# The b product of the recurrence layer, issued by TensorE in step 3 of a unit in place of step 4

**Trace summary.** How to read it: one execution, slowest core, us unless ns; L and a number is a source line. 1 busy time by engine, 2 the same in 40 slices (tenths; PEclk the granted TensorE clock), 3 DMA queues, 4 the chain that set the end, 5 groups by cost and what they waited for, 6 DMA issues and landing times. The chain is left out here.

```text
span 1314.4 us, 19724 instructions
## 1 busy us (share of the span) xinstructions
PE 1033.0 (79%) x6240; PEld 735.3 (56%) x6240; DVE 1158.5 (88%) x1692; ACT 853.6 (65%) x1525; POOL 1103.0 (84%) x803
## 2 busy tenths in 40 slices
PE   5899999779577777877778777787777877775688
PEld 3666666657345555554555545555455554553466
DVE  4999999888279898898988989889898898989788
ACT  3544444377567766778667686676867768665395
POOL 5888878688188988989889898898988989879696
PEclk9999999979877888989889898898988989888889
DMA  4000000000131303113031130311303213030002
GB/s 179 1 1 0 0 0 0 0 1 1 50 150 75 137 1 138 65 74 137 1 138 67 72 137 1 138 72 66 137 1 137 79 60 137 2 137 1 1 33 97
DMA packets 17911, 82.98 MB, mean 63 GB/s; under 512 B 3872, under 2 KB 4640, under 8 KB 9504
## 3 DMA queue, kind: packets, MB, share of 16 engines
q1 hardware_dynamic: 17824, 81.90, 15.8%
HBM read 77.17 MB, written 4.72 MB: 62 GB/s over the span
## 5 line engine op out<-in xcount | busy, mean ns | idle before, releaser
L981 DVE TENSOR_TENSOR_SCAN mamba_states<-mamba_decay,mamba_states 128x512 f32<-128x512 f32 x512 | 591.2, 1205 | 45.9 <-ACT mamba_decay L1278 43.1
L923 POOL TENSOR_TENSOR mamba_states<-mamba_states,mamba_b_all 128x1024 f32<-128x1024 f32 x192 | 451.5, 2367 | 73.5 <-DVE mamba_states L981 73.4
L1278 ACT ACTIVATE mamba_decay<-mamba_delta,mamba_a_neg 128x510 f32<-128x510 f32 x512 | 345.4, 686 | 145.4 <-DVE mamba_states L981 145.1
L917 POOL TENSOR_TENSOR mamba_states<-mamba_dx,mamba_b_all 128x1024 f32<-128x1024 f32 x112 | 264.8, 2386 | 10.4 <-PE mamba_ps_st L1095 10.4
L1027 PE MATMUL mamba_ps_y<-ident,mamba_states 128*128 128x128 f32 x1536 | 209.3, 282 | 40.0 <-POOL mamba_states L923 40.0
L1027 PEld LDWEIGHTS mamba_ps_y<-ident,mamba_states 128*128 128x128 f32 x1536 | 174.1, 145 | 82.3 <-POOL mamba_states L923 54.3
L969 DVE TENSOR_TENSOR mamba_states<-mamba_ps_dx,mamba_b_all 128x1024 f32<-128x1024 f32 x144 | 173.4, 1204 | 3.1 <-ACT mamba_ps_dx L1259 3.1
L1095 PE MATMUL mamba_ps_st<-ident,mamba_states 128*128 128x128 f32 x512 | 87.6, 299 | 89.3 <-ACT mamba_lifted_st L1270 89.3
L625 PE MATMUL att_ps_sum<-att_kv,att_triangle 128*128 128x288 f32 x512 | 142.2, 410 | 18.0 <-POOL att_kv L495 17.2
L495 POOL TENSOR_TENSOR att_kv<-att_qk,att_v_one 128x1152 f32<-128x1152 f32 x64 | 137.7, 2172 | 9.0 <-DVE att_qk L538 7.7
L1095 PEld LDWEIGHTS mamba_ps_st<-ident,mamba_states 128*128 128x128 f32 x512 | 66.3, 155 | 105.6 <-issue 104.1
(11 more groups left out here) (135 smaller groups left out, 1803.1 us busy)
## 6 DMA issues: line engine op xcount, KB each, us to landing
mamba_b_all<-b_rows SPq DMA_DIRECT2D x64, 1024.0 KB, 8.3
mamba_b_diag<-b_rows SPq DMA_DIRECT2D x64, 64.0 KB, 9.7
out_x<-x_res SPq DMA_DIRECT2D x16, 256.0 KB, 2.0
x_res<-in_x SPq DMA_DIRECT2D x1, 3584.0 KB, 13.7
x_res<-in_x SPq DMA_DIRECT2D x1, 512.0 KB, 4.1
conv_w<-in_conv_w SPq DMA_DIRECT2D x1, 512.0 KB, 4.3
b_rows<-mamba_b_t SPq DMA_DIRECT2D x16, 32.0 KB, 1.6
w_in<-in_W_in SPq DMA_DIRECT2D x1, 256.0 KB, 9.5
```

The lines of the kernel that those rows point to most:

```text
L917: nc.gpsimd.tensor_tensor(pair(k), dx[:, u % 2, h, :].unsqueeze(1).broadcast_to([P, GS, UC]), b_all[:, u % 2, GS * j:GS * (j + 1), :], ALU ...
L923: nc.gpsimd.tensor_tensor(states[:, k % NSC], states[:, k % NSC], b_all[:, u % 2, GS * j:GS * (j + 1), :], ALU.mult).then_inc(read_out, 1)
L981: nc.vector.tensor_tensor_scan(flat, decay[:, n % ND].rearrange("p s t -> p (s t)"), flat, 0.0, ALU.mult, ALU.add).then_inc(scanned, 1)
L1278: nc.scalar.activation(decay[:, n % ND, :, 1:SEQ], seqs(delta[:, u % 2, h, :])[:, :, 1:SEQ], ACT.Exp, scale=a_neg[:, h, GS * j + g:GS * j ...
```

**Old kernel.**

- profiled execution: 1316.13 us, span 1314.4 us
- VectorE (DVE) busy: 1158.5 us, 88%
- GpSimd (POOL) busy: 1103.0 us, 84%
- TensorE (PE) matmuls busy: 1033.0 us, 79%
- ScalarE (ACT) busy: 853.6 us, 65%
- scans, L981: 512 x 1205 ns, 591.2 us
- reads on GpSimd, L923: 192 x 2367 ns, 451.5 us
- mean granted TensorE clock: 0.909 of full speed

**Task.**

```python
x = x + attention(layernorm(x))
x = x + ffn(layernorm(x))
x = x + recurrence(layernorm(x))     # below
x = x + ffn(layernorm(x))

def recurrence(x):
    xc, z = split(x @ W_in)                      # 256 channels each
    xc = silu(causal_conv(xc, conv_w) + conv_b)  # 4 taps, per channel
    B = (xc @ W_xproj)[..., 16:]                 # the b product: 16 values a position
    delta = softplus(xc @ W_dt + b_dt)
    A = -exp(A_log)
    s[t] = exp(delta[t] * A) * s[t-1] + (delta[t] * xc[t]) * B[t]
    y[t] = sum_n(s[t, n] * B[t, n]) + Dp * xc[t]
    return (y * silu(z)) @ W_out
```

**Change tried.** In PE's list, `b_matrix(u + 1)` is issued in step 3 of unit u, behind that step's `multiply` and ahead of that step's `lift`. Before, it was issued in step 4, behind `skip_term` and `multiply` and ahead of `dt_matrix(u + 1, 0)`. The lists of the other engines are as they were.

```diff
@@ -1158,7 +1158,7 @@
                         total(v, j)
                     if k == 0 and nxt:
                         conv(u + 1, 1, (2, 3))
-                    if k == 4 and nxt:
+                    if k == 3 and nxt:
                         b_matrix(u + 1)
                     if k == 4 and nxt:
                         dt_matrix(u + 1, 0)
```

**Forecast.** VectorE was taken to set the pace in the recurrence layer. About 2.1 us less waiting before its scans, times 15 units, gave 32 us, from 1316.4 to 1284.5 us; range 1277 to 1299.

**Outcome.** Faster: a run takes 2.8% less time than it did.

The kernel after takes 1278.78 us (median of 4 runs, 1277.42 to 1281.52), beside 1316.22 us for the kernel before. The ratio is 0.9716, with a 95% interval of 0.9698 to 0.9734: 37 us less. The profiled execution has a span of 1276.7 us, where the one of before had 1314.4 us, and the mean granted clock of TensorE is 0.921 where it was 0.909.

What follows compares the result with a forecast made beforehand.

Steps and rivals of the forecast that it cites:

- Two gaps of 2.43 us, of which about 2.1 go in each unit: VectorE's waits before two scans in steps 5 and 6, 1.35 and 1.08 us; about 2.1 us saved per unit.
- the case that the prediction had put second: The dt product runs slower in b's place, as b did at 2.63 us; about 1.5 us a unit remain, 1294 us.
- ScalarE is late because it stood 3.08 us in front of its copy of b: Ahead of the scans of steps 5 and 6: ScalarE's 3.08 us wait for PE's b product makes the decay factors late.
- Nothing behind the b product in TensorE's order is delayed: In step 3 the two b matmuls should end well before 708.99, inside PE's idle 4.47 us, delaying no later PE work.
- The way to the other side: b ahead of the lift delays lift, copy and decay some 0.3 us a unit, about 1321 us; chance of slower 0.03.
- GpSimd can follow: Over the 13 middle units GpSimd waits 57.9 us for VectorE's scans, some 4.5 us each, more than VectorE gains.

**Why the prediction came out near the measured time, and what it missed.**

The change puts two small matmuls (the b product) into a pause of TensorE in step 3, and takes them out of its list in step 4. It was predicted to save 32 us, for 1284.5 us; measured were 1278.8 us, 37 us less than before. The time lay inside the range, but the sum behind it gave all of the gain to the order of the work. TensorE's clock has a large share in it: 14 us when it comes on top of the new order, 27 us when it comes alone. That the forecast came so near is in part luck.

- **Main cause.** VectorE's scans of steps 5 and 6 wait for decay factors, these for ScalarE's copy of a lifted tile (transposed states), and this for TensorE's next lift, which makes that tile. From the lift of step 3 to that of step 4 TensorE took 6.94 us before and takes 3.63 us after. Two things shorten it. The b product no longer stands in between: with one of its two matmuls left out, so that the pause was only half filled and the clock low behind it in each unit, the kernel took 1293.0 us, 24 us less than before. And what stays in between runs at 2.4 GHz: with the b product left where it was, and a second, unneeded one put into the pause, the kernel took 1289.7 us, 27 us less, and the skip term (TensorE's product right behind the lift) took 1.06 us in each unit where it had taken about 1.75. Neither alone gives 37 us, and the two are not to be added up, since 24 and 27 are more than 37: both draw on the same idle time of VectorE, which was 45.9 us before the scans, and 9.7 us are left.

- **"Two gaps of 2.43 us, of which about 2.1 go in each unit": near in size, with a part of the reason missing.** In two units of three both gaps are gone, in the third 1.17 us are left, so 2.04 us go on average. But the prediction took this from the order alone, and at a low clock the order does not give it. With the half-filled pause and the low clock, 1.74 and 0.64 us of the gaps were left in turn, the dt product (the input of delta, made right behind the b product before) took 2.93 to 3.19 and 1.98 us in turn, and the kernel took 1293.0 us. That is close to the case that the prediction had put second: the dt product slow in the place of b, 1294 us. What lifted the kernel from there to 1278.8 us is the clock, which the prediction allowed for only as a loss. The row that spoke for the gain was there: the skip term at 1.75 us and the b product at 2.63 us right behind a pause of 4.47 us, with a granted clock of 0.50 from 710 to 712 us.

- **What the sum left out.** The wait for delta, just behind the two gaps, fell from 1.28 to 0.61 us in two units of three, and a gap of 0.2 us before a scan of step 3 went too. Against this stands the new wait for the output projection below. In the third unit, where the clock fell all the same (0.50 from 848 to 852 us), the 1.28 us before delta are left.

- **"ScalarE is late because it stood 3.08 us in front of its copy of b": true of the first gap, not of the second.** With that copy moved behind the next decay factors, and TensorE's list untouched, ScalarE still waited for b (2.47 us), but the first gap vanished, the second grew from 1.08 to 2.54 us, and the kernel took 1316.3 us (ratio 0.9995). The prediction had the right successor to that wait, the next lift, and took its lead of about 2 us for the gain; it measured 3.31 us where the clock stays up and 1.37 us where it falls.

- **"Nothing behind the b product in TensorE's order is delayed": held.** In the unit at 741 us the b product takes 1.89 us, and TensorE waits 1.67 us more for ScalarE before it lifts. The way to the other side, a late convolution output or a lower clock that would make the kernel slower, did not come: even in the units in which the clock falls, the second lift comes 1.37 us sooner. That the place is what counts, and not the step, shows with the b product in step 3 but behind the lift: the pause is 4.47 us again, the product takes 3.38 us, and the kernel took 1322.1 us, more than before.

- **"GpSimd can follow": held in the sum, with a price.** Its waits for the scans fell from 57.9 us (400 to 1100 us) to 34.8 us (400 to 1080 us), so it has room left. But TensorE's adding up of the reads (`total`) now waits 53.3 us for GpSimd where it waited 19.1, in steps 8 and 9 up to 4.7 us at a time, the output projection behind it takes up to 3.62 us where it took 2.05, and VectorE's addition of the output waits for it, 13.1 us in the whole kernel where it was 4.7.

The Trainium skill ("TensorE: Matmul & The Clock Gate", section "HAM oscillation — how this bites in real kernels") describes TensorE falling back to the slow clock in a wait between two groups of matmuls and starting the next group cold, over and over. The traces agree in part. With the pause half filled the clock is at 0.50 before the pause ends, and the lift behind it takes 1.09 us. In the kernel before, from 490 us on, the lift behind the pause of 4.47 us still takes 0.63 us, and the clock falls only after it: 0.91 from 708 to 710 us and 0.50 from 710 to 712.

What is left open: why the clock falls in each third unit of the kernel after and not in all or none. The pause before the b product is 2.25 to 2.27 us in the four slow units and 1.47 to 1.91 us in the ten others; whether that is the reason, and why it is longer there, is not shown. Nor is the split of the 37 us exact. No kernel that would settle it was run.

**What to carry to other kernels.**

Where TensorE stands idle before a chain that others wait for, read the durations behind the pause: if the same matmul is slower there than elsewhere, a pause can cost twice, and independent work moved into it can pay more than its own length: here the lifts came 3.31 us closer for a b product of 2.63 us. Look for the wait that would take over before crediting the wait one sees: here ScalarE's wait of 3.08 us could be taken from in front of the decay factors, and nothing was gained. And where an engine in the middle gets faster, look for the next pause that this opens, here TensorE's in steps 8 and 9.

**What was not expected of the hardware.**

- Two matmuls a unit whose result nobody reads made a kernel 27 us faster (1289.65 beside 1316.78 us), with the granted clock at 1.00 from 540 to 544 us, behind the pause.
- Taking away one matmul a unit from the kernel after made it 14 us slower (1292.95 beside 1278.78 us).
- Pause and low clock do not coincide. In the kernel before the clock is 1.00 from 706 to 708 us, in which TensorE does nothing, and 0.50 from 710 to 712 us, in which it is busy throughout. Elsewhere it is low before the pause ends: with the half-filled pause it is 0.50 from 590 to 592 us, and the lift comes at 591.44. In both the slow work stands behind the pause.
